# Two joint channel pairs instead of one, three waiting pieces instead of four, ten held band groups and five flag buffers, in a binarised depthwise convolution

## The edit

Pairs 14 and 15 are joint, where only pair 15 was, so a pass has 14 one-sided steps, four joint ones stand between the passes, and an image still has 32 steps. `joint_flags` stays one buffer for one pair, so the flags of the second joint pair wait until the products of the first are done. The buffer of waiting pieces shrinks from 16 to 12 columns, and right-side pieces 3 to 13 are loaded straight into the slot. Ten groups of bands are held and 22 are built in each pass; five flag buffers let the flags run four steps ahead. No function is changed, only these constants and the list.

```diff
-AHEAD = 4
+AHEAD = 3
 AHEAD_COLS = AHEAD * CW
...
-JOINT = 1
+JOINT = 2
 APART = PAIRS - JOINT
 JOINT_END = APART + JOINT * PAIR
 STEPS = JOINT_END + APART
...
-HELD = 9
+HELD = 10
 BUILDS = GROUPS - HELD
...
-BEHIND = (1, 3, 5, *range(6, APART + PAIR), *[APART + PAIR - 1],
+BEHIND = (1, 3, 5, 7, *range(8, APART + PAIR), *[APART + PAIR - 1] * 2,
           *[n for k in range(1, JOINT) for n in [APART + PAIR * (k + 1) - 1] * PAIR],
           JOINT_END - 1, JOINT_END,
           *[min(JOINT_END + k, STEPS - 1) for k in (2, 4, *range(5, APART + LEAD))])
-FLAG_BUFS = 4
+FLAG_BUFS = 5
```

## The computation

```python
x: (16, 112, 112, 256) f32          # images, rows, columns, channels
kernel: (3, 3, 256, 1) f32

v = group_norm(x, 32 groups)        # 8 channels share a mean; only the sign of (x - mean) is used
xq = where(v >= 0, 1, -1)
kq = where(kernel >= 0, 1, -1)
out = x + conv2d(xq, kq, SAME, feature_group_count=256)   # depthwise 3x3
```

## The kernel as it stood

| what | before |
|---|---|
| median of 3 runs | 1262.59 us (1261.47 to 1268.63) |
| the profiled execution | 1270.06 us, span in the trace 1268.3 us |
| busy: PE, PEld, DVE | 891.3, 861.3, 1057.5 us |
| busy: ACT, POOL | 744.2, 984.0 us |
| DMA | 444.03 MB, mean 350 GB/s; hardware queue 94.0% of 16 engines |
| chain that ended last | PE 43%, POOL 19%, issue 16%, DMA 9%, DVE 7% |

### Its profile

One profiled execution on the slowest core, in us unless ns is written; L12 is line 12 of the kernel. 1 busy time (PEld: TensorE's weight loads), 2 busy tenths in 40 slices (PEclk: granted clock), 3 DMA queues, 4 the chain that ended last, 5 costly groups with the idle time before them and its releaser, 6 DMA issues.

```text
span 1268.3 us, 55641 instructions
## 1 busy us (share of the span) xinstructions
PE 891.3 (70%) x24208; PEld 861.3 (68%) x24208; DVE 1057.5 (83%) x1042; ACT 744.2 (59%) x3109; POOL 984.0 (78%) x780
## 2 busy tenths in 40 slices
PE   1377868677677777768676776767767687677773
PEld 0367768677676777768676776767667686676762
DVE  3398988989799887889989898997878978789794
ACT  5992385592838559084673828567382865718600
POOL 8297986878698786888968788886768868689594
PEclk9998978879889888887979898897878968888797
DMA  9839999999999998999999999999999999899949
GB/s 375 325 120 371 378 393 332 391 358 409 378 368 374 359 396 320 390 376 339 395 358 403 358 399 380 347 391 354 379 335 371 371 353 363 330 322 324 311 144 266
DMA packets 134903, 444.03 MB, mean 350 GB/s; under 512 B 14819, under 2 KB 29155, under 8 KB 134662
## 3 DMA queue, kind: packets, MB, share of 16 engines
q1 hardware_dynamic: 134662, 440.47, 94.0%
HBM read 234.89 MB, written 205.52 MB: 347 GB/s over the span
## 4 chain that ended last, share of the span: by engine, by line
PE 43%; POOL 19%; issue 16%; DMA 9%; DVE 7%; SPq 3%; ACT 3%; POOLq 0%; DVEq 0%; ACTq 0%
PE conv L452 38%; POOL bands L334 19%; DMA out_dram<-slots 5%; DVE flags L559 4%; DMA slots<-x_dram 4%; PE conv L461 2%; PE averages L425 2%; ACT slots L366 2%; SPq L203 2%; SPq L194 1%; DVE slots L584 1%; ACT waiting L366 1%; DVE slots L574 1%; DVE slots L577 0%; DVE slots L576 0%
## 5 line engine op out<-in xcount | busy, mean ns | idle before, releaser
L334 POOL TENSOR_TENSOR bands<-pattern,word_mask 124x672 int32<-124x672 int32 x745 | 966.4, 1337 | 238.6 <-PE conv L452 160.0
L452 PE MATMUL conv<-flags,bands 124*128 124x56 fp8e4 (+1 forms) x23040 | 797.6, 199 | 294.9 <-issue 217.9
L452 PEld LDWEIGHTS conv<-flags,bands 124*128 124x128 fp8e4 x23040 | 773.8, 104 | 318.8 <-issue 317.1
L366 ACT ACTIVATE slots<-slots 112x320 f32<-112x320 f32 (+1 forms) x1024 | 518.9, 509 | 442.2 <-DMA slots<-x_dram 442.2
L584 DVE TENSOR_TENSOR slots<-slots,conv 112x896 f32<-112x896 f32 x480 | 519.6, 1084 | 135.5 <-PE conv L452 133.2
L559 DVE TENSOR_TENSOR flags<-slots,averages 112x912 fp8e4<-112x912 f32 x480 | 521.2, 1099 | 40.6 <-PE averages L425 40.4
L366 ACT ACTIVATION_READ_ACCUMULATOR slots<-slots 112x1 f32 x1024 | 192.2, 188 | 0.0
L366 ACT ACTIVATE waiting<-waiting 112x128 f32<-112x128 f32 x512 | 149.8, 294 | 0.5
L425 PE MATMUL averages<-sums,averager 112*112 112x2 f32 (+4 forms) x384 | 65.2, 278 | 45.3 <-POOL sums L339 33.1
L366 ACT ACTIVATION_READ_ACCUMULATOR waiting<-waiting 112x1 f32 x512 | 95.8, 187 | 0.0
L425 PEld LDWEIGHTS averages<-sums,averager 112*112 112x112 f32 x384 | 59.3, 227 | 47.1 <-issue 35.1
(11 more groups left out here) (24 smaller groups left out, 32.3 us busy)
## 6 DMA issues: line engine op xcount, KB each, us to landing
out_dram<-slots SPq DMA_DIRECT2D x434, 448.0 KB, 7.6
slots<-x_dram SPq DMA_DIRECT2D x360, 512.0 KB, 7.4
waiting<-x_dram SPq DMA_DIRECT2D x60, 512.0 KB, 8.7
slots<-x_dram SPq DMA_DIRECT2D x24, 448.0 KB, 8.0
out_dram<-slots SPq DMA_DIRECT2D x28, 224.0 KB, 4.0
slots<-x_dram SPq DMA_DIRECT2D x16, 112.0 KB, 5.6
waiting<-x_dram SPq DMA_DIRECT2D x4, 448.0 KB, 13.3
slots<-kern_dram SPq DMA_DIRECT2D x1, 9.0 KB
```

Of the source, the lines that this page charges most:

```text
L334: nc.gpsimd.tensor_tensor(dst, src, msk, ALU.mult).then_inc(bands_ready, 1)
L366: nc.scalar.activation(here, here, ACT.Copy, accum_out=sums[:, part, g:g + 1]).then_inc(sums_ready, 1)
L452: product = nc.tensor.matmul(sums_to[:, lo:hi], bands[:, at:at + FULL], moving[:, lo + off:hi + off], start=dw == 1, stop=dw == 2)
```

## On the chip

The edit cost 6.3% of the run time.

The changed kernel takes 1344.55 us, median of 4 runs (1334.63 to 1352.88), against 1262.99 us for the kernel before: ratio 1.063, 95% interval 1.053 to 1.074. The forecast was 1254 us, faster. The profiled execution took 1352.41 us (span 1350.4 us, against 1268.3).

The account below looks back on a forecast made before the run. Bound by the order of steps more than by one engine, with transfers as second limit: -1.3 + 1.6 - 2.2 = -1.9 us an image, 30 us over 16 images, a third counted (10 us), giving 1254 us, range 1238 to 1276.

Parts of the forecast that it names:

- The close of the left pass: At the turn between passes: one product, two flags and four adds, 7.7 us instead of 6.1, so 1.6 us more an image.
- A build less in the left pass: GpSimd's builds in the left pass: one build of 1.3 us fewer, taken to lie on the chain of waits.
- A step less in the right pass: Right pass, where VectorE sets the pace: one flag and one add fewer, 2.2 us less an image.
- One more store before the last landing: Transfers: one waiting piece less puts one more 448 KB store, 1.1 us, before the last right-side piece has landed.
- The transfers as a limit in a part of the images: Where the landing starts the next image, the gain is gone and 1.1 us lost; a third of 30 us counted.
- The way to the other side: Landing binds nearly every image, later left-pass end delays stores: 16 times 1.1 us lost, near 1280 us; slower had chance 0.25.
- The DMA share of 0.99: Middle of the run: share 0.99 where a full stretch shows 1.03, so at most about 4% can be won.

## Looking back

### Why the prediction was wrong

The main cause: the second joint pair makes the left pass end later and the missing waiting piece makes the next right side land later, and both lie on one loop, called the transfer loop here (left pass, stores, loads, sums, next left pass), that had only about 1 us of slack. The image period went from 75.7 to 81.1 us. The landing is the time from the left pass's last joint add to ScalarE's start on the last pieces of the next image's right side; the close is the part of the left pass from its last one-sided add to its last joint add. The joint pair alone cost 2.2%, the waiting piece alone 1.7%, the two together 5.2% and the whole change 6.3%; with everything but the joint pair the cost was 1.6%. About half of the lengthening of the left pass is the single joint flag buffer: with one buffer for each joint pair and the flags made ahead, at nine held groups, the left pass went from 44.2 to 42.5 us (40.7 before the change) and the time fell from 1331.9 to 1297.7 us.

Point by point:

- **The close of the left pass was priced 1.6 us longer; it got 5.9 us longer (4.0 to 9.9).** This is the term of the sum that failed, and with the next image's start counted as bound by the transfers in a part of the images only (below) it made a gain out of a loss. I had put one product of 1.2 us ahead of the second pair's flags, a figure read from one product of the kernel before. Both products of the first joint pair have to end before those flags, and they end 3.5 us after the last one-sided product (mean of twelve images, 2.4 to 6.9); in the kernel before two joint products had ended 3.4 us after it. VectorE works in order, so with the flags next in its list it also left the first pair's finished product unadded: it idled 5.9 us in one image, 2.4 us in the mean. Behind that come two flags, four adds and the next pass's first flag, seven operations of 1.05 us or so, 7.4 us: 9.8 in all, against 3.2 us of operations and 0.8 us of waiting before. The sum also set 7.7 us, counted from a joint product, against 6.1 us, counted from the last build, and so left out the one-sided product of 1.5 us between them.
- **A build less in the left pass, 1.3 us off the chain: not found.** The kernel with ten held groups, five flag buffers, three waiting pieces and one joint pair took 1.016 times the time of before, the one with three waiting pieces alone 1.017. GpSimd did lose 40 us of busy time; it only waited longer (its idle time ahead of builds rose from 238.6 to 367.2 us). The one-sided part of the left pass fell by 1.0 us, though a flag and an add, 2.2 us of VectorE's work, had left it; with nine held groups and all else of the change it was 34.5 us against 35.7. I had taken one image, with 19 builds in a row in its chain of waits, for the rule; in the left pass ahead of that one, in the kernel before, 8 stand in it (start us, us, what):

```profile
501.37 10.42 POOL bands L334 x8
```

- **A step less in the right pass, 2.2 us off: found, and worth nothing.** The right pass fell from 34.3 to 30.5 us, of which the second joint pair alone gave 2.4. But VectorE then stood idle 4.3 us an image, where it had been 0.5, until the next image's data had come. I had counted this gain as time although the transfers were already close behind.
- **One more store before the last landing, 1.1 us: the right mechanism, too small.** The landing came 1.7 us later with three waiting pieces alone. A load of 512 KB also moves behind the left pass's end, beside the store of 448 KB; I counted the store alone. At 410 GB/s, the rate by which I had priced the store, the two would be 2.4 us.
- **The transfers as a limit in a part of the images: wrong.** This is the overlap that failed: I took a third of the computing gain as kept. In the changed kernel the first flag follows the start of the last sums by 1.6 or 1.7 us in each of the twelve images read, with nothing else to wait for, so the transfer loop binds them all. In the kernel before that distance was 1.5 to 6.0 us, mean 3.0: the 1.3 us above the least is the slack that I should have read first.
- **The way to the other side was named, with the wrong size.** I said that the landing could bind nearly every image and that the later end of the left pass delays the stores, but gave a price to the first only and came to 1280 us. The delay of the stores is the larger part, 4.9 us of longer left pass an image.
- **The DMA share of 0.99 was read as a cap on the gain only.** Over the middle of the run it fell to 0.93. Before, the share stood at 1.03 in the 6 us after a left pass's end at 536.3 us; after the change the engines ran dry ahead of such an end, at a share of 0.13 from 568 to 574 us, where the first store was issued at 576.07 us. TensorE's granted clock over the middle of the run hardly moved, 0.85 before and 0.84 after.

The Trainium skill, in Perfetto Trace Analysis, under Optimization Strategy, says that the same gap repeating on an engine can mean that there is too little room for the next tile, such as too few buffers. The trace agrees: the wait ahead of the joint flags stood in 16 images, 37.7 us in all, and was 0.0 us with a second joint flag buffer.

VectorE was the busiest of the computing engines, and its busy time did not move (1057.5 and 1056.9 us) while the span grew by 82 us; in this case the measured loop through the transfers decides.

Open: two joint buffers together with four waiting pieces was not tried, so whether a second joint pair can be made to pay is not known. Whether the tenth held group costs up to 1% beside two joint pairs (5.2% with nine, 6.3% with ten, intervals that overlap) is not settled either. The costs of the two parts depend on their order: the second joint pair added 2.2% by itself and about 3.4% on top of the missing waiting piece.

### What to carry to other kernels

Where work on one side of a buffer releases its stores, and those the loads that the next round starts from, add up each loop for one round from the trace and compare them before pricing a change: a gain in the part that only the shorter loop holds is worth nothing, and two small delays on one loop add in full once its slack is spent. Work that is merged for both sides moves into the pass that ends first, and so delays the stores of that side even where the total work is the same. When a single buffer is to be used twice in a row, price the whole turn: every product that reads it, the refill, and what the in-order engine can't do while it waits.

### What the runs showed of the hardware

TensorE pauses in a pattern that no wait on another engine explains. These are pieces of the chain of waits of the changed kernel:

```profile
548.00 3.11 issue
551.11 6.01 PE conv L452 x125
557.12 0.61 issue
```

Again and again 125 or 126 products run, in 3.6 to 6.1 us, and then TensorE is idle for 0.6 to 3.2 us with nothing waited for, also in the middle of a step (53 times in this trace; in the kernel before 76 times). The short bursts have the long pauses, as in a later image of the same chain:

```profile
631.92 4.97 PE conv L452 x125
636.90 1.17 issue
638.07 3.59 PE conv L452 x125
641.66 2.76 issue
```

Burst and pause are 6.14 us together in the first pair and 6.35 us in the second, although the bursts differ by 1.4 us. The granted clock tells slow and quick bursts apart in these two images (the slow burst of 551.11 us and the quick one of 638.07 us, as stretches: us, then busy by engine, PEclk, DMA share, GB/s; a PEclk of 0.50 is 1.2 GHz throughout, 1.00 is 2.4 GHz):

```profile
551.11:557.12 6.01, 6.01 (x125) 5.86 (x125) 5.47 (x6) 0.00 (x0) 6.01 (x5) 0.50 1.03 414
638.07:641.66 3.59, 3.59 (x125) 3.50 (x125) 3.04 (x4) 0.00 (x0) 3.59 (x4) 1.00 1.02 410
```

The burst at the lower clock took 2.4 us longer, and the pause behind it was 0.61 us instead of 2.76: most of what the lower clock cost there came out of the pause. Other bursts in this trace took 4 to 5.7 us at a granted clock of 1.00, short waits inside them included, so the clock is not all that makes one long.

What ends the pauses can be read from the records of the DMA packets. Besides data the profile shows packets of kind instruction, 187 of 16 KB each on queue 8 here and 193 before, about one for every 125 products. Counting pauses of over 0.5 us, all 53 of them end 1.2 to 1.8 us after such a packet has ended (all 76 in the kernel before too, 1.2 to 1.6 us after it), where about a tenth would by chance. So the pauses go with the loading of instructions; what sets the time of these packets no run tested. Such pauses also fall into the close of a left pass, where VectorE has nothing else to do: in the image in which that close took 13.5 us instead of the mean 9.9, TensorE had a pause of 3.0 us ahead of the first joint product.
